# An audio tower on one core: unread matmuls ahead of the frames, first-layer scales in tile groups and the unit product on GpSimd

### Which function is being tuned?

```python
# tokens: 64 clips x 25 frames, DIM 192; 12 heads of 16 in the first attention
out = log(power(rfft(frames * window)) @ mel.T + 1e-6) @ dct.T @ w_proj + b_proj
# first attention, on h = layernorm(out)
wq  = round(clip(w / s, -1, 1)) * s,  s = mean(abs(w)) + 1e-5      # ternary weights
qkv = h @ wq.T                                                     # 3 x 12 heads x 16
u   = x / (sum(abs(x), head) + 1e-5)                               # for q, k and v
q_q = round(clip(u / q_s, -1, 1)),  q_s = mean(abs(u)) + 1e-5      # one scale over all tokens
attn = (q_q @ k_q.T) * scale * q_s * k_s                           # then ternary again, @ v_q
# then a ternary feed-forward layer (w_in, w_out with their own mean(abs(w))),
# a float32 attention with a gate, and a routed layer of 16 experts
```

### What does the change do?

Four things. Seven unread matmuls (`unread`, written to a bank that is overwritten later) run on TensorE from the first memset until the constants land, four ahead of the embedding's weights and three behind; the fused weights go ahead of the last mel matmul and their copies ahead of the last logarithm. The broadcast vectors and the later weights are loaded only once the feed-forward weights are in; the sums of the latter go from ScalarE to VectorE, ahead of the tiles' statistics, and their rounding stands ahead of the loop on ScalarE. The first layer's scales are made in groups of 6, 6 and 1 tiles: GpSimd makes the inverse deviations, scales the sums and rescales the inverses, VectorE takes the reciprocals. The mean uses x/(x + e) = 1 - e/(x + e), so it sums the inverses and the ratio is not made. In the loop, GpSimd takes the product with the unit scale and the values' clip. Several semaphores are merged into `weights_mm` and `weights`.

```diff
@@ sync
+            sp.dma_start(win_raw, w_in).then_inc(sem("in_ffn"), 16)
+            sp.dma_start(wout_raw, w_out0).then_inc(sem("in_ffn"), 16)
+
+            sp.wait_ge(sem("in_ffn"), 32)
             for dst, src in ((ginb, g_in), (goutb, g_out), (boutb, b_out), (lnwb, ln_w)):
                 sp.dma_start(dst[:, :], src.partition_broadcast(ROWS)).then_inc(sem("in_vec"), 16)
-            sp.dma_start(win_raw, w_in).then_inc(sem("in_ffn"), 16)
-            sp.dma_start(wout_raw, w_out0).then_inc(sem("in_ffn"), 16)
@@ tensor
+            def unread(n):
+
+                for _ in range(n):
+                    pe.matmul(bank[3][:, 0:256], logmel[:, 0:128], logmel[:, 0:256], start=True, stop=True)
+
+            pe.wait_ge(sem("filled"), 1)
+            unread(4)
             pe.wait_ge(sem("in_tok"), 32)
...
+            unread(3)
             pe.wait_ge(sem("in_const"), 16)
...
             mel(2)
-            mel(3)
-
-
-            pe.wait_ge(sem("w_centT"), 1)
-            pe.wait_ge(sem("wq0_ternary"), 1)
+
+
+            pe.wait_ge(sem("weights"), 3)
             for half in range(2):
...
-                mm.then_inc(sem("w_fused_mm"), 1)
+                mm.then_inc(sem("weights_mm"), 1)
+            mel(3)
@@ scalar
-            act.wait_ge(sem("in_ffn"), 32)
-            act.activation(win16[:, :, :], win_raw, ACT.Abs, accum_out=COLSUM[0:KC, 1:2])\
-                .then_inc(sem("colsum"), 1)
...
+            act.wait_ge(sem("ffn_scales"), 1)
+            act.activation(win_raw, win_raw, ACT.Copy, scale=R_W[0:KC, 0:1], bias=ROUND)\
+                .then_inc(sem("w_rounded"), 1)
...
-            pipeline(act, [(qkT0_copy, 0), (round_ffn, 0), (abs_sum, 2)], NT)
+            pipeline(act, [(qkT0_copy, 0), (abs_sum, 2)], NT)
@@ vector
+            v.wait_ge(sem("in_ffn"), 32)
+            v.tensor_reduce(COLSUM[0:KC, 1:2], win_raw, AX.XY, ALU.add, apply_absolute_value=True)\
+                .then_inc(sem("colsum"), 1)
+            v.tensor_reduce(COLSUM[:, 2:3], wout_raw, AX.XY, ALU.add, apply_absolute_value=True)\
+                .then_inc(sem("colsum"), 1)
...
+            def spread(k):
+
+                lo, hi = L1_GROUPS[k]
+                v.wait_ge(sem("moments"), hi)
+                v.tensor_scalar(var0[:, lo:hi], moments[:, lo:hi, 1], 1e-5, None, ALU.add)\
+                    .then_inc(sem("var0"), 1)
+
+            def invert(k):
+
+                v.wait_ge(sem("l1_scaled"), k + 1)
+                v.reciprocal(groups(l1inv, k), groups(l1unit, k)).then_inc(sem("l1_inv"), 1)
...
+                if t == 5:
+                    spread(0)
+                if t == 8:
+                    invert(0)
+                if t == 11:
+                    spread(1)
...
-            link(v.tensor_scalar(rstd0[:, :], rstd0[:, :], S_W[0:ROWS, :], None, ALU.mult))
...
-            link(v.tensor_tensor(l1sum, l1sum, row_scale, ALU.mult))
-            link(v.tensor_scalar(l1unit, sums, 1e-5, None, ALU.add))
-            link(v.reciprocal(l1inv, l1unit))
-            link(v.tensor_tensor(l1ratio, sums, l1inv, ALU.mult))
...
+            invert(1)
...
+            invert(2)
...
+            v.wait_ge(sem("l1_pool"), 9)
+            for lo, hi in ((0, 1), (1, NT)):
+                v.tensor_tensor(
+                    l1unit.rearrange("p (t g n) -> p t g n", t=NT, g=3)[:, lo:hi],
+                    l1ratio.rearrange("p (t g n) -> p t g n", t=NT, g=3)[:, lo:hi],
+                    R_QKV[0:ROWS, :].unsqueeze(1).unsqueeze(3).to_broadcast([ROWS, hi - lo, 3, HEADS]),
+                    ALU.mult).then_inc(sem("l1_unit"), 1)
...
             def ternary(t):
-                link = chain(v, "ternary_step", t, 2)
-                link(v.tensor_tensor(
-                    unit.rearrange("p (g d) -> p g d", d=D0),
-                    tile_of(qkv, t).rearrange("p (g d) -> p g d", d=D0),
-                    tile_of(unit3, t).unsqueeze(2).to_broadcast([ROWS, 3 * HEADS, D0]), ALU.mult))
-                link(v.tensor_scalar(whole, unit, ROUND, ROUND, ALU.add, ALU.subtract))
+                v.wait_ge(sem("unit"), t + 1)
+                at_least(v, sem("values16"), t)
+                at_least(v, sem("qk_ternary"), t)
+                v.tensor_scalar(whole, unit, ROUND, ROUND, ALU.add, ALU.subtract).then_inc(sem("whole"), 1)
+                v.wait_ge(sem("whole"), t + 1)
                 at_least(v, sem("qk_turned"), t)
...
-                v.tensor_scalar(tile_of(v16, t), whole[:, 2 * DIM:3 * DIM], 1.0, -1.0,
-                                ALU.min, ALU.max).then_inc(sem("values16"), 1)
@@ gpsimd
+            g.memset(logmel, 1.0).then_inc(sem("filled"), 1)
             g.memset(w_all, 0.0).then_inc(sem("filled"), 1)
-            g.memset(logmel, 1.0).then_inc(sem("filled"), 1)
...
+            def apply(k):
+
+                lo, hi = L1_GROUPS[k]
+                g.wait_ge(sem("l1sum"), hi)
+                link(g.tensor_tensor(l1sum[:, lo:hi, :], l1sum[:, lo:hi, :], rows_scale(scale0, k), ALU.mult))
+                g.tensor_tensor(by_tile(l1unit, k), l1sum[:, lo:hi, :],
+                                eps5[:, :].unsqueeze(2).to_broadcast([ROWS, hi - lo, 3 * HEADS]), ALU.add)\
+                    .then_inc(sem("l1_scaled"), 1)
...
+            scales(0)
+            apply(0)
+            rescale(0)
+            scales(1)
+            apply(1)
+            scales(2)
+            rescale(1)
+            rescale(2)
+
+            def units(t):
+
+                if isinstance(t, int):
+                    g.wait_ge(sem("l1_unit"), min(t, 1) + 1)
+                at_least(g, sem("whole"), t)
+                g.tensor_tensor(
+                    unit.rearrange("p (g d) -> p g d", d=D0),
+                    tile_of(qkv, t).rearrange("p (g d) -> p g d", d=D0),
+                    tile_of(l1unit.rearrange("p (t n) -> p t n", t=NT), t)
+                    .unsqueeze(2).to_broadcast([ROWS, 3 * HEADS, D0]), ALU.mult).then_inc(sem("unit"), 1)
+
+            def values(t):
+
+                g.wait_ge(sem("whole"), t + 1)
+                g.tensor_scalar(tile_of(v16, t), whole[:, 2 * DIM:3 * DIM], 1.0, -1.0,
+                                ALU.min, ALU.max).then_inc(sem("values16"), 1)
+
+            units(0)
+            for t in range(1, NT):
+                values(t - 1)
+                units(t)
+            values(NT - 1)
```

More of the change, by code:

```diff
@@ L53 @@
 NEG = -1.0e30
+L1_GROUPS = ((0, 6), (6, 12), (12, 13))
 CONST = {}
@@ L188, in build @@
         rstd0 = sb("rstd0", [ROWS, NT])
+        scale0 = sb("scale0", [ROWS, NT])
+        eps5 = sb("eps5", [ROWS, 6])
         small = sb("small", [128, 64])
@@ L400, in _ @@
             ident = C("ident")
+            def unread(n):
[3 more added lines that the diff above has]
+            unread(4)
             pe.wait_ge(sem("in_tok"), 32)
             pe.matmul(bank[7][0:AUG, 0:DIM], dct_sb, wproj_sb, start=True, stop=True)\
-                .then_inc(sem("emb_mm"), 1)
+                .then_inc(sem("weights_mm"), 1)
+            unread(3)
             pe.wait_ge(sem("in_const"), 16)
@@ L409, in _ @@
             pe.matmul(bank[6][:, 0:1], C("ones", KC), COLSUM[0:KC, 0:1], start=True, stop=True)\
-                .then_inc(sem("wsum_mm"), 1)
+                .then_inc(sem("weights_mm"), 1)
             def spectrum(w):
@@ L426, in _ @@
             spectrum(1)
-            pe.wait_ge(sem("w_cent"), 1)
+            pe.wait_ge(sem("weights"), 1)
             for c in range(2):
@@ L431, in _ @@
                                   ident[0:AUG, 0:AUG])
-            mm.then_inc(sem("w_cent_turned"), 1)
+            mm.then_inc(sem("weights_mm"), 1)
             pe.wait_ge(sem("in_mel"), 16)
@@ L458, in _ @@
                         .then_inc(sem("qkv_mm"), 1)
+            pe.wait_ge(sem("colsum"), 3)
+            pe.matmul(bank[6][:, 0:1], C("ones", KC), COLSUM[0:KC, 1:2], start=True, stop=True)
+            pe.matmul(bank[6][:, 1:2], C("ones"), COLSUM[:, 2:3], start=True, stop=True)\
+                .then_inc(sem("weights_mm"), 1)
             pe.wait_ge(sem("l1_parts"), 2)
@@ L501, in _ @@
             pe.matmul(bank[5][:, NT - 1:NT], C("ones", LAST), abs0[0:LAST, NT - 1:NT],
-                      start=True, stop=True).then_inc(sem("abs0_mm"), 1)
+                      start=True, stop=True).then_inc(sem("weights_mm"), 1)
             def pv0(t):
@@ L798, in _ @@
             log(2)
-            log(3)
             for half in range(2):
-                act.wait_ge(sem("w_fused_mm"), half + 1)
+                act.wait_ge(sem("weights_mm"), half + 4)
                 copy(w_all[0:AUG, DIM + half * 288:DIM + (half + 1) * 288], bank[5 + half][0:AUG, 0:288])\
                     .then_inc(sem("w_all"), 1)
+            log(3)
             for t in range(NT):
@@ L812, in _ @@
                     .then_inc(sem("qkv"), 2)
-            act.wait_ge(sem("in_ffn"), 32)
-            act.activation(win16[:, :, :], win_raw, ACT.Abs, accum_out=COLSUM[0:KC, 1:2])\
-                .then_inc(sem("colsum"), 1)
```

(113 more changed lines are left out.)

### What did one profiled run look like?

How to read it: one execution, slowest core, us unless ns; L and a number is a source line. 1 busy time by engine, 2 the same in 40 slices (tenths; PEclk the granted TensorE clock), 3 DMA queues, 4 the chain that set the end, 5 groups by cost and what they waited for, 6 DMA issues and landing times.

```text
span 669.5 us, 11420 instructions
## 1 busy us (share of the span) xinstructions
PE 485.1 (72%) x3655; PEld 393.0 (59%) x3656; DVE 396.7 (59%) x948; ACT 305.9 (46%) x690; POOL 168.8 (25%) x186
## 2 busy tenths in 40 slices
PE   5943332276789878778898878877641499999994
PEld 1423221154577666666766756656531488999994
DVE  3378995455786898898878987764336311111110
ACT  2555653235464456466455655634010243434440
POOL 1010000011223233233143242132111233444441
PEclk9985555577988999999799999997555699999998
DMA  8300000000000000000000000076624522200000
GB/s 221 127 2 0 0 0 0 0 1 1 1 1 0 15 1 15 13 0 13 13 0 13 0 13 15 1 297 261 248 96 154 197 60 60 58 15 0 0 1 0
DMA packets 8043, 32.11 MB, mean 48 GB/s; under 512 B 2747, under 2 KB 5361, under 8 KB 6766
## 3 DMA queue, kind: packets, MB, share of 16 engines
q1 hardware_dynamic: 4878, 27.62, 11.8%
q0 software_dynamic: 3136, 4.13, 2.3%
HBM read 31.14 MB, written 5.68 MB: 55 GB/s over the span
## 4 chain that ended last, share of the span: by engine, by line
PE 36%; DVE 33%; issue 12%; POOL 7%; ACT 6%; DMA 4%; DVEq 1%; ACTq 0%; SPq 0%; POOLq 0%
PE bank L759 8%; PE bank L743 5%; POOL small L1416 3%; PE bank L748 3%; DVE var L1269 3%; PE bank L456 3%; PE bank L610 2%; DVE big L1213 2%; DVE rowmax L1240 2%; DMA w_mem<-rows_dram,slot_i 2%; POOL heads_mem L1453 2%; ACT big L776 2%; PE bank L600 2%; DVE factor L1278 2%; DVE mean L1262 2%
## 5 line engine op out<-in xcount | busy, mean ns | idle before, releaser
L776 ACT ACTIVATE big<-bank 125x500 f32<-125x500 f32 (+10 forms) x223 | 104.9, 514 | 190.3 <-PE bank L632 40.9
L1416 POOL TENSOR_TENSOR small<-small,cst 125x1 f32<-125x1 f32 (+1 forms) x52 | 38.2, 736 | 219.6 <-DVE small L1167 92.8
L1403 DVE SCALAR_TENSOR_TENSOR w_mem<-bank,w_mem 128x192 f32<-128x192 f32 x28 | 11.7, 418 | 105.1 <-PE bank L759 105.1
L759 PE MATMUL bank<-big,w_mem 128*128 x336 | 61.8, 334 | 0.0
L982 ACT ACTIVATE w_mem<-bank 128x384 f32<-128x384 f32 x56 | 24.4, 488 | 74.1 <-PE bank L748 73.9
L759 PEld LDWEIGHTS bank<-big,w_mem 128*128 128x128 f32 x336 | 53.9, 190 | 3.3
L1477 POOL DMA_INDIRECT w_mem<-rows_dram,slot_i x28 | 28.9, 1031 | 76.9 <-DVE w_mem L1403 64.8
L610 PE MATMUL bank<-big 125*125 125x65 f32 x312 | 45.8, 315 | 2.8 <-ACT big L776 2.8
L610 PEld LDWEIGHTS bank<-big 125*125 125x125 f32 x312 | 44.2, 230 | 3.9 <-issue 3.5
L949 ACT ACTIVATE big<-bank,nmax 125x125 f32<-125x125 f32 x156 | 41.4, 397 | 9.3 <-DVE nmax L1243 9.1
L535 PE MATMUL bank<-big,w_mem 128*128 128x125 f32 x312 | 39.9, 286 | 6.6 <-ACT big L776 6.6
(11 more groups left out here) (258 smaller groups left out, 999.5 us busy)
## 6 DMA issues: line engine op xcount, KB each, us to landing
big<-in_experts SPq DMA_DIRECT2D x8, 2304.0 KB, 10.1
rows_dram<-row SPq DMA_DIRECT2D x13, 219.7 KB
w_mem<-in_w_qkv SPq DMA_DIRECT2D x1, 1728.0 KB, 13.6
big<-in_w_in SPq DMA_DIRECT2D x1, 768.0 KB, 8.7
big<-in_frames SPq DMA_DIRECT2D x4, 156.2 KB
cst<-in_consts SPq DMA_DIRECT2D x1, 597.5 KB, 4.8
wo<-in_w_out SPq DMA_DIRECT2D x1, 576.0 KB, 13.9
w_mem<-rows_dram,slot_i POOLq DMA_INDIRECT x28, 2.2
```

Source lines behind the costliest of these rows:

```text
L759: mm = pe.matmul(bank[5 + p % 2][:, 0:DIM], hidT[p % 2][:, at * SLOTS:(at + 1) * SLOTS], big[:, bass.ds(own + (FF + REST + f * DIM), DIM)] ...
L776: return act.activation(out_, in_, ACT.Copy)
L1416: g.tensor_tensor(small[0:ROWS, a + n:a + 2 * n], small[0:ROWS, a:a + n], C("minus_half", ROWS)[:, 0:n], ALU.pow)\
```

### What were the times without the change?

| what | value |
|---|---|
| median of 3 runs | 669.82 us (669.46 to 672.21) |
| the profiled execution | 671.33 us, span 669.5 us |
| busy: PE, VectorE (DVE), ScalarE (ACT), GpSimd (POOL) | 485.1, 396.7, 305.9, 168.8 us |
| VectorE busy in 17 to 25, 25 to 42, 47 to 100 us | 0.0, 13.2, 48.5 us |
| GpSimd busy in 17 to 42, 47 to 100 us | 0.0, 0.0 us |
| PE's granted clock in 0 to 42, 47 to 118, 170 to 260 us | 1.00, 0.50, 0.94 |
| sum over the first layer's weights (L1000, 96x1152) | 1.29 us |
| reciprocal of the head sums (L1059, 125x468) | 3.08 us |
| rounding to whole numbers (L1090), clip of q and k (L1092), mask (L1100), a tile | 0.46, 0.36, 1.72 us |
| copy of q and k (L776, 128x750), absolute sum and its read (L832), a tile | 0.79, 1.45 + 0.19 us |

### Faster or slower?

The edit saved 2.7% of the run time.

The changed kernel takes 657.31 us (median of 5, 648.55 to 659.15) against 670.4 us before (median of 5, 669.46 to 677.18): the ratio estimated over these executions is 0.9731, 95% interval 0.968 to 0.9781, and the two medians alone give 0.9805.

The account below looks back on a forecast made before the run. It took the kernel as one chain through TensorE until the projection starts, then through VectorE from the projection's end to the scores' end. Savings of 4 + 4 + 10 = 18 us gave 652 us, range 644 to 660.

Parts of the forecast that it names:

- Front: Up to the projection, a chain through TensorE: 4 us off the start of the projection's tail, not the full 7.
- the higher rate: Front passes on TensorE: projection's 0.33 us for 384 columns against the spectra's 0.71 for 400; part of them reach it.
- VectorE's new work: Front: sums of the feed-forward weights, about 3 us, two early variances and a reciprocal, set against the front's gain.
- The fused weights ahead of the last mel product: Front, on TensorE: this order counted on as part of the 4 us gain, without a size of its own.
- Middle: Last variance to first unit product: VectorE's 12.3 us become 7.5, less 0.7 for the slower first product; 4 us saved.
- the slower first product: End of the middle: the first unit product costs 0.7 us more, taken off that term's saving.
- VectorE worked alone in these 12.3 us: Before the change, from last variance at 43.24 to first unit product at 55.57, only VectorE was taken to work.
- Loop: Ternary loop, all VectorE at 3.60 us a tile: expected 2.8 us, so 0.8 x 13 = 10 us saved.
- GpSimd's ring of product, rounding and clip: Ternary loop: product about 1.4 us, clip about 0.6, rounding 0.46, near 2.6 us a tile.
- Behind the scores nothing changes: After the attention scores, to the end of the kernel: no gain or loss expected.

### Why the time fell by 13 us, near the forecast, though not by its sum

The main cause is the loop that makes q, k and v ternary: with the unit product and the values' clip on GpSimd a tile takes 2.63 us in place of 3.60, and the kernel with both put back on VectorE took 666.64 us against 656.85, 9.8 us more. In the traces, too, the stretch from the start of the projection to the first product of values is 9.8 us longer with both put back. Next come the seven matmuls that nobody reads, which keep TensorE at work ahead of the frames: without them it took 662.2 us, 5.3 more, and the first product of values came 8.0 us later.

- **Front, forecast 4 us, measured 7.7 at the last variance.** Mis-sized. The forecast let the higher rate reach part of the front only and charged VectorE's new work to it. The spectra ran at 0.36 us a pass from the first on. The sums of the feed-forward weights (2.28 and 0.94 us) ran from 14.3 to 17.4 us, where VectorE had been idle, and were done before the projection began at 17.8.
- **The fused weights ahead of the last mel product**, counted as part of that gain, don't show: without the unread matmuls, but with the new order, the projection started at 25.5 us, against 24.6 and 23.8 in two traces from before the change. The order was not tried by itself.
- **Middle, forecast 4 us, measured 3.5.** From the last variance to the first unit product 12.3 us became 8.1, less 0.7 for the slower first product (1.41 us in place of 0.67). The size was right. That VectorE worked alone in these 12.3 us was misread: 2.46 were GpSimd's inverse deviations and 1.0 were two sets of matmuls on TensorE. No run took the grouped scales back, so this term is read from the traces only.
- **Loop, forecast 10 us, measured 10.4.** From the first rounding (56.26 to 45.21 us, 11.0 gained) to the sums of the scores (21.4 gained). The size was right and the limit was not: the forecast had GpSimd's ring of product, rounding and clip near 2.6 us. It measured 1.17 + 0.46 + 0.51 = 2.14, and GpSimd idled about 1 us ahead of each clip; the ring that closes is mask 1.73, scores 0.69, and 0.2 of waits, since there is one set of score banks.
- **"Behind the scores nothing changes": this step failed.** The instructions are the same, but the time isn't. At the first product of values 21.5 us had been gained; the medians show 13 to 15. A trace of 655.76 us, near the median, had the full gain there (89.3 us against 111.1) and then took 564.8 us to the end, where the kernel before had taken 558.4 in its first trace. The difference lies in TensorE's clock: for the same 3327 records of matmuls it was busy 439.8 us there, against 430.8. After the clock's first rise it fell back to 0.5 for 14 us twice, against once for 6 us, and the third and fourth tiles took 3.0 and 3.4 us longer. Later, a tile takes 25.5 us at the full clock and about 28.2 with a dip of 10 us.
- **Why the dips fell so more often** stays open. A second trace of the kernel before, of 675.82 us, had the long stage as well (563.7 us from the first product of values to the end), so the change's instructions don't make it. Like against like, the change brings 22.8 us between the two traces with a short stage (671.33 and 648.55 us) and 20.1 between two with a long one (675.82 and 655.76). The medians show less, as the long stage seems commoner with the change: of 38 executions of the kernel before, timed beside these runs, 24 took at most 672.64 us and 14 at least 673.94, while of nine of the changed kernel one took 648.55 and eight 655.76 or more. That these groups are the two stages is inferred from one trace in each. Delaying the later layers by dead memsets on VectorE didn't settle it: by the medians a delay of 25.5 us cost 17.6 and one of 12.7 cost 12.6, but the first one's trace had a short stage, and the second one's a long stage and late loads besides.
- **A second, smaller loss came with late loads.** In two of five traces with unread matmuls the constants landed at 8.4 and 8.7 us in place of 6.1 to 6.5, the embedding's weights at 9.1 and 9.3 in place of 6.5 to 6.7, and the projection started 3.4 to 4.0 us later (21.2 and 21.4 us against 17.5 to 17.8). Most of this is the loads': VectorE's sum over the first-layer weights, which the chain on TensorE waits for, ended at 10.9 and 11.2 us in place of 8.6 to 9.0. The three unread matmuls behind the wait for the embedding's weights held that chain about 1 us more, to 12.1 and 12.3 us. How many of the timed executions paid this isn't known, and a kernel without these three was not tried.

So the forecast of 652 us was near the time by luck, because two errors met: 21.5 us gained where 18 were summed, and 6 to 8 of them lost by the medians; in the trace near the median all of the loss stood behind the scores, where none was expected.

The page "TensorE: Matmul & The Clock Gate" of the Trainium skill, in its Part 1 on the clock gate, has TensorE's clock follow how busy the engine has been, at 1.2 or 2.4 GHz. This case's traces agree at the start: 0.71 and 0.36 us for the same spectrum pass, without and with matmuls ahead of it. For the dips they settle less: in the first trace of the kernel before, TensorE was busy 7.0 of 11 us ahead of one dip and 29.6 of 38 ahead of the next.

### What carries over to other kernels?

Work on an engine that idles while a load is under way can cost nothing, and matmuls that nobody reads were worth 8 us here by the first product of values, as a chain of real ones follows; those placed between a wait for a load and a result that another engine needs held that result about 1 us when the load was late, so put them ahead of the wait. Moving 1.0 us of 3.6 from the engine that bounds a loop gives all of it only until the next ring closes, so look for that ring (here one set of score banks) ahead of moving more. And a gain ahead of a long stage at a changing clock is judged by a median over executions and two traces of each kernel, not by one profile: here one pair of traces showed 22.8 us and the medians 13.

### What was not expected of the hardware?

- In the kernel before, the granted clock of 9 to 24 us is recorded as 1.00, yet the spectrum passes there took 0.71 us, and 0.36 behind unread matmuls under the same 1.00. At the start of this program the duration of a known matmul told the rate, and the record didn't.
- GpSimd's product over 576 columns took 1.165 us (median of 13) beside VectorE's mask, which stayed at 1.72 us, as before. The first took 1.40 us; VectorE's product of two operands from SBUF ran beside its first 0.4 us. All five traces with this product on GpSimd have it so. The page "GPSIMD Engine Reference" of the Trainium skill, in section 1, Specifications, has the two engines share their way to SBUF and contend when VectorE's instruction reads two inputs there; the 1.40 us agree, but no run here tells this from another cause in the first product.
- A load of 10.5 KB, issued behind 1 MB of other loads, landed between 6.4 and 7.0 us in six traces and at 9.1 and 9.3 us in two. In these two the 597.5 KB of constants ahead of it were late too, 8.4 and 8.7 us in place of 6.0 to 6.5.
